# A piece of the side projections moved ahead of the weighting of a half's first two pairs of heads

### What does this kernel compute?

```python
h = relu(layernorm(x))                          # x: 32 x 256 x 512, float32
edges = ln(attn(q(h), k(h), v(h), adj.T) + h)   # 8 heads of 64, masked softmax over 256
nodes = ln(h + attn(q2(h), k2(edges), v2(edges), adj))
out = x + ln(nodes + w2 @ gelu(w1 @ nodes))     # hidden size 2048
```

### What was edited?

In every half with side pieces, step (4, 1) of the side goes from between the weighting of pairs 0 and 1 to ahead of pair 0. The copies of j = 4 out of PSUM move with it: on ScalarE and on VectorE they now belong to place 1. The third place is gone.

```diff
 SIDE_PIECES = [
-    ([(2, 0), (2, 1), (3, 0)], [(3, 1), (4, 0)], [(4, 1)]),
-    ([(5, 0), (5, 1), (6, 0)], [(6, 1), (7, 0), (7, 1)], []),
+    ([(2, 0), (2, 1), (3, 0)], [(3, 1), (4, 0), (4, 1)]),
+    ([(5, 0), (5, 1), (6, 0)], [(6, 1), (7, 0), (7, 1)]),
 ]
-SIDE_SPLITS = [([2], [3], [4]), ([5], [6, 7], [])]
+SIDE_SPLITS = [([2], [3, 4]), ([5], [6, 7])]
...
                     weigh_values(h, 2 * q)
-                    side_pieces(h, q, 2)
                     weigh_values(h, 2 * q + 1)
...
                     late.heads_out(act, h, 2 * q)
-                    side_splits(h, q, 2)
                     if h.is_first:
                         weight_hi(WEIGHTS_AT_QUADS[q])
...
                     if h.is_second and q == 1:
                         biases()
-                    side_splits(h, q, 2)
                     if h.is_first:
                         weight_lo(WEIGHTS_AT_QUADS[q])
```

More of the change, by code:

```diff
@@ L39 @@
 SIDE_PIECES = [
-    ([(2, 0), (2, 1), (3, 0)], [(3, 1), (4, 0)], [(4, 1)]),
-    ([(5, 0), (5, 1), (6, 0)], [(6, 1), (7, 0), (7, 1)], []),
-]
-SIDE_SPLITS = [([2], [3], [4]), ([5], [6, 7], [])]
-SECOND_PIECES = [([(2, 0), (2, 1), (3, 0)], [(3, 1)], []), ([], [], [])]
-SECOND_SPLITS = [([2], [3], []), ([], [], [])]
+    ([(2, 0), (2, 1), (3, 0)], [(3, 1), (4, 0), (4, 1)]),
+    ([(5, 0), (5, 1), (6, 0)], [(6, 1), (7, 0), (7, 1)]),
+]
+SIDE_SPLITS = [([2], [3, 4]), ([5], [6, 7])]
+SECOND_PIECES = [([(2, 0), (2, 1), (3, 0)], [(3, 1)]), ([], [])]
+SECOND_SPLITS = [([2], [3]), ([], [])]
 FIRST_EDGES_PIECES = [(j, c) for j in (0, 1, 4, 5, 6, 7) for c in range(2)]
 FIRST_EDGES_SPLITS = [0, 1, 4, 5, 6, 7]
[L51 to L54, removed]
+END_PIECES = [([(2, 0), (2, 1), (3, 0)], [(3, 1)]), ([], [(0, 0), (0, 1), (1, 0), (1, 1)])]
+END_SPLITS = [([2], [3]), ([], [0, 1])]
+LAST_PIECES = [([(6, 1), (7, 0), (7, 1)], []), ([], [])]
+LAST_SPLITS = [([6, 7], []), ([], [])]
 BETWEEN_PIECES, BETWEEN_SPLITS = [(4, 0), (4, 1), (5, 0), (5, 1), (6, 0)], [4, 5]
```

### What does the profiler show before the change?

The page is one execution under the profiler, slowest core; times in us unless marked ns, Lnnn a source line. Parts: engine busy times, 40 slices in busy tenths (PEclk is TensorE's granted clock), DMA queues, the critical chain, the costliest instruction groups (busy, mean ns, idle before and its releaser), DMA issues. The chain is left out here.

```text
span 3257.2 us, 64550 instructions
## 1 busy us (share of the span) xinstructions
PE 3206.2 (98%) x24140; PEld 2688.6 (83%) x24140; DVE 1681.6 (52%) x4599; ACT 1410.5 (43%) x3885; POOL 1484.4 (46%) x1130
## 2 busy tenths in 40 slices
PE   8999999999999999999999799999999999999998
PEld 7788888888888888888888688888888888888886
DVE  4555555555555555555555454444444444444444
ACT  5666666666666666666666521111111111111111
POOL 1455555555656555555555333333333333222234
PEclk9999999999999999999999899999999999999999
DMA  3223233332333232332322421111111111111110
GB/s 130 60 75 76 76 75 76 76 82 72 76 82 76 76 77 75 78 76 73 82 73 76 119 86 52 52 52 52 52 52 52 52 52 49 29 40 44 46 52 26
DMA packets 521794, 217.68 MB, mean 67 GB/s; under 512 B 385472, under 2 KB 465344, under 8 KB 521536
## 3 DMA queue, kind: packets, MB, share of 16 engines
q1 hardware_dynamic: 521536, 214.24, 24.9%
HBM read 148.14 MB, written 66.06 MB: 66 GB/s over the span
## 5 line engine op out<-in xcount | busy, mean ns | idle before, releaser
L831 PE MATMUL proj_ps<-matrices 128*128 128x256 f32 (+1 forms) x2560 | 814.0, 318 | 8.1 <-DVE matrices L1158 4.1
L832 PE MATMUL proj_ps<-matrices 128*128 128x256 f32 (+1 forms) x2560 | 779.7, 305 | 0.0
L833 PE MATMUL proj_ps<-matrices 128*128 128x256 f32 (+1 forms) x2560 | 779.6, 305 | 0.0
L1612 ACT ACTIVATE hid<-hid_ps,b_c 128x512 f32<-128x512 f32 x256 | 176.6, 690 | 1156.5 <-PE hid_ps L1555 1156.5
L1046 ACT ACTIVATE probs<-quad_ps,neg_max 128x256 f32<-128x256 f32 x1024 | 468.7, 483 | 197.1 <-DVE neg_max L1181 197.1
L831 PEld LDWEIGHTS proj_ps<-matrices 128*128 128x128 f32 x2560 | 487.6, 190 | 74.4 <-issue 33.9
L1653 DVE CAST hid_hi<-hid 128x512 fp32r<-128x512 f32 x256 | 157.0, 613 | 721.0 <-ACT hid L1612 721.0
L833 PEld LDWEIGHTS proj_ps<-matrices 128*128 128x128 f32 x2560 | 487.9, 191 | 22.2
L832 PEld LDWEIGHTS proj_ps<-matrices 128*128 128x128 f32 x2560 | 488.4, 191 | 16.3
L1181 DVE CUSTOM_DVE_ANT_0 quad_ps<-quad_ps,mask 128x256 f32<-128x256 f32 x1024 | 397.5, 460 | 200.2 <-PE quad_ps L900 187.1
L1553 PE MATMUL hid_ps<-z_t_hi,matrices 128*128 128x512 f32 x1024 | 399.3, 390 | 6.0 <-PEq L414 5.3
(11 more groups left out here) (128 smaller groups left out, 5348.7 us busy)
## 6 DMA issues: line engine op xcount, KB each, us to landing
pe<-x SPq DMA_DIRECT2D x32, 512.0 KB, 3.5
pe_rows<-pe SPq DMA_DIRECT2D x32, 512.0 KB, 2.8
pe_again<-pe_rows SPq DMA_DIRECT2D x32, 512.0 KB, 4.0
node_rows<-rows SPq DMA_DIRECT2D x64, 256.0 KB, 2.9
z_blocks<-node_rows SPq DMA_DIRECT2D x64, 256.0 KB, 4.3
z<-node_rows SPq DMA_DIRECT2D x16, 1024.0 KB, 6.8
xr<-x SPq DMA_DIRECT2D x16, 1024.0 KB, 8.2
out<-xr SPq DMA_DIRECT2D x64, 256.0 KB, 2.0
```

The costliest lines, as they stand in the source:

```text
L831: mm(out, stat_hi, mov_hi, start=first, stop=False)
L832: mm(out, stat_hi, mov_lo, start=False, stop=False)
L833: return mm(out, stat_lo, mov_hi, start=False, stop=last)
```

### How fast was the old version?

| what | value |
|---|---|
| median of 3 runs | 3260.27 us (3259.15 to 3261.02) |
| the profiled execution, its span | 3259.02 us, 3257.2 us |
| TensorE (PE) busy | 3206.2 us, 98% of the span |
| VectorE (DVE), ScalarE (ACT), GpSimd (POOL) busy | 52%, 43%, 46% |
| granted TensorE clock | 0.994 of full |
| attention part | about the first 1850 us; the last weighting starts at 1842 us |
| DVE idle until the DMA of blocks from edge_rows, 200 to 1800 us | 130.1 us in 28 waits |

### What was expected?

The prediction took TensorE, 98% busy, to bound the attention part, with VectorE's order deciding. About 2.2 us lost in one half and 0.2 us saved in the other made +2.0 us a pair, +60 us over 30: 3318 us, range 3290 to 3338.

### Faster or slower?

Change in run time: +2.6%.

The changed kernel takes 3344.57 us (median of 6 runs, 3342.14 to 3352.06) beside 3259.68 us before; the ratio is 1.0264 with a 95% interval of 1.0251 to 1.0277. It is 84.9 us slower. The forecast was 3318 us with a range to 3338: the direction held, the size did not.

What follows compares the result with a forecast made beforehand.

Steps and rivals of the forecast that it cites:

- TensorE saves something by weighting the pairs in one run: On TensorE in attention: 16 weighting matmuls in a row save 0.34 us per half, 61 halves, about 20 us.
- The variance comes 2.8 us later and the edge blocks with it: On VectorE: row_moments and the variance come 2.8 us later; in attention 2 normalisation, store, load and turn_blocks hang on it.
- VectorE is held by the blocks and the next maxima come late: VectorE stuck at turn_blocks until about 1035.6; next half's maxima and exponentials 2.8 us late, against 0.6 us slack.
- TensorE loses 2.2 us a pair there: At TensorE's transposes in the half after attention 2: about 2.2 us lost, that half's saving included.
- Later maxima in the second quads eat 0.14 us a pair: In the other half of each pair: later second-quad maxima eat perhaps half of its saving, leaving 0.2 us.
- The failed step: The sum over the kernel: +2.0 us per pair of halves, 30 pairs, +60 us.

### Why the prediction had the cause right and the size wrong

The main cause of the 84.9 us is VectorE's order: in the halves of attention 2 the low part of projection group j = 4 now stands ahead of the statistics of the edge rows (`row_moments`). Everything up to the edge blocks comes later, VectorE waits for the blocks, and the maxima behind them in its stream, which TensorE's transposes need by way of the exponentials, come too late. With VectorE's old order put back alone, and the changed order kept on TensorE and ScalarE, the kernel took 3242.06 us instead of 3344.57 us, 102.5 us less; with the new order on VectorE alone, and TensorE and ScalarE as before, it took 3417.77 us against 3259.54 us before.

- **TensorE saves something by weighting the pairs in one run.** Right. Forecast were 0.34 us a half, 20 us; with VectorE's old order 17.5 us were left, over 61 halves 0.29 us each.
- **The variance comes 2.8 us later and the edge blocks with it.** Right. Before, the statistics started 11.12 us after the first scores of their half (1016.41 against 1005.29); after, 13.80 us (1001.98 against 988.18): 2.7 us. The way from there to the transpose of the blocks took 15.9 us, 16.4 us before.
- **VectorE is held by the blocks and the next maxima come late.** Right, and tested: with the transpose of the edge blocks moved behind those maxima, and the variance as late as in the change, the kernel took 3261.77 us, 82.8 us less than the change. VectorE's queue does not step over an instruction whose data is missing; in the change it sat idle 7.2 us, to 1017.85, and began the maxima at 1019.23, though their scores had begun at 1015.77; before, the maxima followed 1.1 us after the start of their scores (1034.33 against 1033.20, the two rows of the kernel before under this list). This is what the Trainium skill says of the queues of ScalarE, VectorE and GpSimd in "PSUM — Partial Sum Buffer", section "Engine vs sequencer instructions": they are strictly first in, first out. The trace agrees, with that 7.2 us.
- **TensorE loses 2.2 us a pair there, its saving included, so about 2.5 us without it, 76 us over 30 pairs.** The mechanism held, and the size nearly. The changed kernel has 117.5 us outside TensorE's busy time, the one with VectorE's old order 3240.7 - 3189.1 = 51.6 us: 65.9 us, or 2.2 us a pair. The interruption of TensorE's stream adds a little busy time: a pair that kept the full clock had TensorE busy 55.46 us (988.18 to 1045.11 us), a pair with VectorE's old order 55.19 us (995.77 to 1050.96 us), by estimate some 8 us over 30 pairs. Together that is 74 us.
- **Later maxima in the second quads eat 0.14 us a pair.** Wrong. With the statistics late in the halves of attention 1 only, the time was 3242.77 us, 0.7 us above that with all statistics early, and in the trace of the change no transposes of a second quad wait between 200 and 1800 us. The maxima there did come later, 1.6 us after the start of their scores (1003.70 against 1002.09) where the old order had 1.0 us, and TensorE had the slack for it. It is used up when the delay is larger: with VectorE's new order on the old TensorE order, a wait of 0.64 us appears in a second quad.
- **The failed step: the sum took TensorE's waits as the only cost, +60 us.** It left out what the waits do to TensorE's clock. The two kernels with the same order on TensorE differ in its busy time by 3224.1 - 3189.1 = 35.0 us, and the mean granted clock was 0.983 in one and 0.994 in the other. Some 8 of the 35.0 us are the interruptions above, by estimate; the other 27 us or so, what is left, go to the lower clock. It fits the pairs: in the 13 with full clock between 168 and 1811 us TensorE was busy 55.4 to 55.7 us, in the 15 in which it fell 56.9 to 58.1 us. The sum with all terms is -17.5 (saving) + 65.9 (waits) + 8 (interruptions) + 27 (clock) = 83 us, against 84.9 us measured. The kernel before had shown nearly full clock, and I carried it over to a kernel that waits every 57 to 61 us. (The forecast's own terms, 3260 + 60, give 3320 us, where 3318 us was written.)

Timelines of the kernel before, PE and then DVE: the first scores of that quad, and the first of its maxima.

```profile
1033.20 0.39 PE L900 MATMUL quad_ps<-k_hi,q_hi 64*128 64x256 f32 x2
```

```profile
1034.33 0.43 DVE L1181 CUSTOM_DVE_ANT_0 quad_ps<-quad_ps,mask 128x256 f32<-128x256 f32 x1
```

The Trainium skill bears on the last point: "TensorE: Matmul & The Clock Gate", section "What's actually happening", says that a gate sets the array's clock by how busy the engine has been of late and that it knows two levels. The trace agrees: its record holds only full clock and 0.50, and the fall at 1196.2 us came behind a wait of 1.29 us and within one of 1.36 us. Its section "HAM oscillation — how this bites in real kernels" describes a loop whose wait in each turn drops the clock again in each turn. Here it was so in 15 of the 28 pairs of halves from 168 to 1811 us, and in the other 13 the clock stayed full.

### What carries over to other kernels?

When work moves on one engine, look at the streams of the engines that serve it: a copy that is moved along "with its matmul" can overtake the head of a long chain (statistics, normalisation, store, load, transpose) that ends in a blocking wait. Ask of such a blocking wait what stands behind it, and put the work that the busiest engine waits for ahead of it. And where a forecast adds regular waits to a TensorE that never waited, add its clock: here the waits cost 66 us, the interrupted stream some 8 us of busy time and the clock some 27 us more, the last two by estimate.

### What did the runs show that was not expected?

- Short waits can halve the clock. Between 1192.5 and 1203 us TensorE had two waits, 1.29 and 1.36 us, close together, and ran at half clock for 6.8 us, busy in all but the first 0.6 us of them; 256-column matmuls started every 0.21 us instead of 0.12 us.
- The length of the wait does not settle whether the clock falls. Waits of 1.65 and 1.36 us in one pair (286.69 to 345.11 us) left it at 1.00 throughout, and so did a single wait of 1.36 us in another (988.18 to 1045.11 us); a single wait of 1.36 us in a third (1340.16 to 1398.51 us) was followed by 3.4 us at half clock. What decides it stays open here.
- The price differs from pair to pair. From scores to scores the 13 pairs with full clock took 56.9 to 58.7 us, the 15 in which it fell 58.4 to 60.9 us, beside 55.8 us before (1005.29 to 1061.11).
- The changed TensorE order with VectorE's old order is a gain: 3242.06 us, 0.54% under the kernel before.
